# Moving side rows and running rows in fifths instead of whole tiles in a four-layer graph network

**Profiler page.** How to read it: one execution, slowest core, us unless ns; L and a number is a source line. 1 busy time by engine, 2 the same in 40 slices (tenths; PEclk the granted TensorE clock), 3 DMA queues, 4 the chain that set the end, 5 groups by cost and what they waited for, 6 DMA issues and landing times.

```text
span 19439.2 us, 125968 instructions
## 1 busy us (share of the span) xinstructions
PE 4708.0 (24%) x20806; PEld 3707.9 (19%) x20806; DVE 7124.8 (37%) x16320; ACT 1018.8 (5%) x4397; POOL 13144.4 (68%) x13050
## 2 busy tenths in 40 slices
PE   3222122211666666666510000000032000000002
PEld 2100000000565655666410000000021000000001
DVE  5444444443333433433331111111123444444444
ACT  0000000000000000000000000000021000000000
POOL 4666666766666666666657777777755666666664
PEclk7555555555555555555555555555566555555555
DMA  2222222221333333333211111111123333333331
GB/s 71 79 68 70 68 67 70 68 69 54 89 93 92 93 92 90 92 93 93 70 41 47 47 46 47 47 47 47 47 84 121 95 97 94 97 95 97 96 95 54
DMA packets 1464730, 1467.46 MB, mean 75 GB/s; under 512 B 727134, under 2 KB 1226293, under 8 KB 1464536
## 3 DMA queue, kind: packets, MB, share of 16 engines
q1 hardware_dynamic: 1029704, 830.45, 14.1%
q0 software_dynamic: 416960, 533.81, 10.9%
q10 hardware_dynamic: 18000, 102.41, 1.3%
HBM read 863.04 MB, written 602.69 MB: 75 GB/s over the span
## 4 chain that ended last, share of the span: by engine, by line
issue 31%; another core or an unknown queue 18%; DVE 18%; POOL 17%; PE 9%; DVEq 2%; DMA 2%; ACT 1%; SPq 0%; POOLq 0%; ACTq 0%
POOL gat L643 17%; PE pair L1011 3%; DVE oh_lo L1294 2%; DVE prod L1306 2%; DVE oh_hi L1296 2%; PE bank L1000 1%; DVE cur L1391 1%; DVE run_sb L1661 1%; DVE ar L1684 1%; DVE ag_idx L1310 1%; DMA gat<-tab_t,gi 1%; PE bank L988 1%; PE bank L1002 1%; DVE run_sb L1693 1%
## 5 line engine op out<-in xcount | busy, mean ns | idle before, releaser
L643 POOL DMA_INDIRECT gat<-tab_b,gi x3125 | 3136.0, 1004 | 1577.0 <-issue 1003.5
L600 POOL DMA_INDIRECT perm<-at,ag_idx x3125 | 3141.0, 1005 | 1544.5 <-issue 923.0
L643 POOL DMA_INDIRECT gat<-tab_x,gi x3125 | 3306.4, 1058 | 1188.4 <-issue 1188.1
L643 POOL DMA_INDIRECT gat<-tab_t,gi x3125 | 3029.5, 969 | 1382.4 <-issue 890.0
L1032 PE MATMUL pair<-ident,tails 128*64 128x128 f32 (+1 forms) x20 | 4.9, 421 | 8809.5 <-DVE tails L1474 4434.2
L1011 PE MATMUL pair<-blk,ohb 128*128 128x65 f32 x7500 | 1765.5, 422 | 12.2 <-DVE ohb L1416 12.1
L1032 PEld LDWEIGHTS pair<-ident,tails 128*64 128x64 f32 (+1 forms) x20 | 3.1, 169 | 8811.2 <-DVE tails L1474 4435.0
L1584 DVE TENSOR_TENSOR run_sb<-p,gat 128x320 f32<-128x320 f32 x625 | 316.9, 507 | 3703.6 <-DMA gat<-tab_x,gi 3698.1
L1011 PEld LDWEIGHTS pair<-blk,ohb 128*128 128x128 f32 x7500 | 1645.9, 329 | 87.8 <-DVE ohb L1416 14.1
L961 PE MATMUL bank<-oh_s,lo_bf 128*128 128x490 bf16 x625 | 368.1, 589 | 3188.9 <-DVE prod L1306 2575.4
L1290 DVE TENSOR_TENSOR oh_s<-iota_bf,st_sh 128x490 bf16<-128x490 bf16 x625 | 418.2, 669 | 1779.5 <-remote 1346.2
(11 more groups left out here) (283 smaller groups left out, 9855.6 us busy)
## 6 DMA issues: line engine op xcount, KB each, us to landing
edge<-start_rows SPq DMA_DIRECT2D x250, 800.0 KB
run<-run_sb SPq DMA_DIRECT2D x250, 800.0 KB
blk<-perm SPq DMA_DIRECT2D x750, 165.0 KB
run<-run_sb SPq DMA_DIRECT2D x125, 900.0 KB
at<-in_edge_attr SPq DMA_DIRECT2D x625, 160.0 KB
start_rows<-zeros ACTq DMA_DIRECT2D x125, 800.0 KB
tab_t<-trow SPq DMA_DIRECT2D x98, 512.0 KB
perm<-at,ag_idx POOLq DMA_INDIRECT x3125
```

The costliest lines, as they stand in the source:

```text
L600: pool.indirect_dma_start(perm_d, rows(perm_d, ag_idx[tp][:, k, s:s + 1]), at[tp][:, s, k, :], None).then_inc(a_sc[tp], 16)
L643: pool.indirect_dma_start(gat[:, k, s, 0:width], None, table, rows(table, gi[tp][:, s, k:k + 1])).then_inc(g_in[k], 16)
```

**Old kernel.**

| what | before |
|---|---|
| median time | 19429.03 us |
| profiled execution, own time | 19440.95 us |
| its span | 19439.2 us |
| POOL busy | 13144.4 us (68%) |
| DVE busy | 7124.8 us (37%) |
| PE busy | 4708.0 us (24%) |
| ACT busy | 1018.8 us (5%) |
| q1 (SyncE's and ScalarE's DMAs) | 1029704 packets, 830.45 MB, 14.1% of 16 engines' span |
| q0 (GpSimd's indirect DMAs) | 416960 packets, 533.81 MB, 10.9% |

**Task.**

```python
# pass b: layer 0, maximum over the edges of a node of a two-layer MLP
h   = relu(concatenate([x[dst], x[src] - x[dst]]) @ W1 + b1)
out = segment_max(h @ W2 + b2, dst, num_segments=n)
# layer 1 needs sums of edge_attr by source; they are formed beside pass b
sums = segment_sum(edge_attr, src, num_segments=n)
# pass c: layer 2, sum of gathered rows
msg_sum = segment_sum(feature[src], dst, num_segments=n)
# pass d: layer 3, attention with a softmax over the edges of a node
kw = typed_head_linear(k[src], rel_att, etype)
qw = typed_head_linear(q[dst], rel_att, etype)
m  = typed_head_linear(v[src], rel_msg, etype)
a  = (kw * qw).sum(-1) * rel_pri[:, etype].T / sqrt_d
ex = exp(a - segment_max(a, dst)[dst])
alpha = ex / segment_sum(ex, dst)[dst]
h  = segment_sum(m * alpha[:, :, None], dst)
# after each of the four layers: x = layernorm(x + layer(x))
```

**Modification.** Each load of a tile's side rows and each store of a tile's running rows becomes five DMAs, one for each of the five chains of a partition. A fifth of the load and a fifth of the store go out behind each group of the tile in work, the last two both behind step 3 (`min(s, KS - 2)`). The waits of VectorE and GpSimd count five times as many increments, and the count for loads and that for stores become two functions. The block loads of pass b keep their place ahead of the loads and stores in `body`. The pass that gathers, and what is computed, stay as they are.

```diff
-        def sides(n, t, tp):
-            return 16 * n * tiles_of(tp) + t * 8 + (16 if tp == 0 else 8)
+        def sides_loaded(n, t, tp):
+            return 16 * SUB * n * tiles_of(tp) + t * (8 * SUB) + (16 * SUB if tp == 0 else 8 * SUB)
+
+        def runs_stored(n, t, tp):
+            return 16 + 16 * SUB * n * tiles_of(tp) + t * (8 * SUB) - (0 if tp == 0 else 8 * SUB)
...
-                def load(t, tp):
-                    sp.dma_start(edge0[tp][:].rearrange("p s k f -> p s (k f)"),
-                                 chains(starts_d)[:, :, bass.ds(t * (KS * F), KS * F)]).then_inc(e_in[tp], 16)
-
-                def store(t, tp):
-                    sp.dma_start(chains(run_d)[:, :, bass.ds(t * (KS * width), KS * width)],
-                                 run_view(tp, width).rearrange("p s k f -> p s (k f)")).then_inc(r_out[tp], 16)
+                def load(t, tp, s):
+                    sp.dma_start(edge0[tp][:, s].rearrange("p k f -> p (k f)"),
+                                 chains(starts_d)[:, s, bass.ds(t * (KS * F), KS * F)]).then_inc(e_in[tp], 16)
+
+                def store(t, tp, s):
+                    sp.dma_start(chains(run_d)[:, s, bass.ds(t * (KS * width), KS * width)],
+                                 run_view(tp, width)[:, s].rearrange("p k f -> p (k f)")).then_inc(r_out[tp], 16)
 
                 def body(t, tp):
                     if c == "b":
                         for i in range(PER):
                             sp.wait_ge(p_mm, t * PER + (i - PER + 1))
                             load_block(t * PER + i, i)
-                    if with_side:
-                        sp.wait_ge(side_done, t * KS)
-                        load(t + 1, 1 - tp)
-                    sp.wait_ge(run_done, t * KS)
-                    store(t - 1, 1 - tp)
+                    for s in range(SUB):
+                        step = min(s, KS - 2)
+                        if with_side:
+                            sp.wait_ge(side_done, t * KS + step)
+                            load(t + 1, 1 - tp, s)
+                        sp.wait_ge(run_done, t * KS + step)
+                        store(t - 1, 1 - tp, s)
...
-                    sp.wait_ge(r_out[tp], 16 + 16 * ("bcd".index(c) + 1) * tiles_of(tp))
+                    sp.wait_ge(r_out[tp], 16 + 16 * SUB * ("bcd".index(c) + 1) * tiles_of(tp))
...
             def phase_b(t, tp, first):
                 v.wait_ge(b_st, t * 2 + 2)
-                v.wait_ge(e_in[tp], sides(0, t, tp))
+                v.wait_ge(e_in[tp], sides_loaded(0, t, tp))
```

More of the change, by code:

```diff
@@ L490, in body @@
                             load_block(t * PER + i, i)
-                    if with_side:
-                        sp.wait_ge(side_done, t * KS)
-                        load(t + 1, 1 - tp)
-                    sp.wait_ge(run_done, t * KS)
-                    store(t - 1, 1 - tp)
+                    for s in range(SUB):
[5 more added lines that the diff above has]
+                        store(t - 1, 1 - tp, s)
                 if with_side:
-                    load(0, 0)
-                    load(1, 1)
+                    for tp in range(2):
+                        for s in range(SUB):
+                            load(tp, tp, s)
                 if c == "b":
@@ L511, in edge_io @@
                 sp.wait_ge(run_done, (T - 1) * KS)
-                store(T - 2, 1)
+                for s in range(SUB):
+                    store(T - 2, 1, s)
                 sp.wait_ge(run_done, T * KS)
-                store(T - 1, 0)
+                for s in range(SUB):
+                    store(T - 1, 0, s)
                 for tp in range(2):
-                    sp.wait_ge(r_out[tp], 16 + 16 * ("bcd".index(c) + 1) * tiles_of(tp))
+                    sp.wait_ge(r_out[tp], 16 + 16 * SUB * ("bcd".index(c) + 1) * tiles_of(tp))
             sp.wait_ge(a_st, 3 * (T + 1))
@@ L649, in node_rows @@
                 for tp in range(2):
-                    pool.wait_ge(r_out[tp], 16 + 16 * (n + 1) * tiles_of(tp))
+                    pool.wait_ge(r_out[tp], 16 + 16 * SUB * (n + 1) * tiles_of(tp))
                 for s in range(SUB):
@@ L669, in _ @@
             for tp in range(2):
-                pool.wait_ge(e_in[tp], 16 * tiles_of(tp))
+                pool.wait_ge(e_in[tp], 16 * SUB * tiles_of(tp))
             for b in range(NBAT):
@@ L1398, in run_max @@
                 if k == 0:
-                    v.wait_ge(r_out[tp], sides(0, t, tp))
+                    v.wait_ge(r_out[tp], runs_stored(0, t, tp))
                 v.wait_ge(b_msg, n + 1)
@@ L1575, in phase_c @@
                 v.wait_ge(c_st, t * 2 + 2)
-                v.wait_ge(r_out[tp], sides(1, t, tp))
+                v.wait_ge(r_out[tp], runs_stored(1, t, tp))
                 for k in range(KS):
@@ L1664, in phase_d @@
                 v.wait_ge(d_st, t * 2 + 2)
-                v.wait_ge(e_in[tp], sides(1, t, tp))
-                v.wait_ge(r_out[tp], sides(2, t, tp))
+                v.wait_ge(e_in[tp], sides_loaded(1, t, tp))
+                v.wait_ge(r_out[tp], runs_stored(2, t, tp))
                 for k in range(KS):
```

**Forecast.** GpSimd's issue of gathers was taken to bound the three passes. The terms -20 us for b, 0 for c, -200 for d and +50 for more DMAs gave -170 us: 19260 us, range 18950 to 19600.

**Outcome.** Change in run time: +0.16%.

The kernel after the change takes 19475.0 us (median of 21 runs) where the kernel before takes 19447.4 us (21 runs) on the same chip: a ratio of 1.0016, with an interval of 1.0010 to 1.0023. It is slower by 28 us, where 170 us less were forecast.

The account below looks back on a forecast made before the run.

Parts of the forecast that it names:

- GpSimd's issue bounds the three passes.: Passes b, c, d: a gather takes about 0.95 us, the next follows after 0.3 us; some 31 us per tile at least.
- Whole-tile bursts make gathers land late; that is 40% of GpSimd's 492 us of waits in pass d, and 200 us come back.: Pass d: late gathers from whole-tile load and store cause about 40% of GpSimd's 492.4 us waits; about 200 us come back.
- Five times as many DMAs cost 50 us.: Whole kernel: five times as many DMAs on the ring add 50 us.
- Pass b trades one burst for another, -20 us.: Pass b: the load-and-store burst is spread, but six block loads, about 1 MB, go out in one bunch; -20 us.
- The other side: late blocks in b and stretched gathers in c, 19750 us.: Late block 0 holds pass b some 3 us per tile, c's gathers stretch, d regains nothing: 19750 us; slower 0.32.

**Why the prediction was wrong.**

It forecast 170 us less; the kernel became 0.16% slower (ratio 1.0016, interval 1.0010 to 1.0023). By pass it counted -20, 0 and -200 us and 50 us for more DMAs; the passes measured -22, -10 and +63 us. The time does lie in the stated range of 18950 to 19600 us, but only because that range takes in no change at all; no change within 0.2% had a chance of 0.13.

The main cause lies in pass d, the attention pass with gathers of 512 B rows. With both transfers in fifths it lasts 4474.1 instead of 4410.7 us, because GpSimd waits longer, ahead of its gathers, for VectorE's accumulation: 1437.7 instead of 1382.4 us of idle time. With the fifths in pass d alone the kernel was 0.30% slower (1.0018 to 1.0041), with them in the other two passes alone 0.12% faster (0.9979 to 0.9996).

- **"GpSimd's issue bounds the three passes."** Right in pass c, where it waits for nothing: 4358.2 to 4348.3 us. In pass d some 430 us of its waits come on top.
- **"Whole-tile bursts make gathers land late; that is 40% of GpSimd's 492 us of waits in pass d, and 200 us come back."** This step failed. The bursts do delay gathers: the last gather of a step had landed within 3.70 us in 95% of the steps before and within 1.66 us after. But that lateness was not what GpSimd mostly waited for. Of its 429.4 us of waits (gaps of over 0.6 us, less the usual 0.3 us) only 26.9 us stood behind a step in which VectorE's chain, once its gathers were there, ran at its usual pace, and the change brought that down to 0.3 us. The other 402.5 us stood behind steps in which the chain itself was slow, and they grew to 485.6 us. With nearly all bytes of SyncE left out of pass d, the pass took 4485.9 us, longer than the 4443.5 us with whole tiles on the same chip, and GpSimd waited 594.9 us for releases, against 509.9 us. The 200 us were never there to be had.
- **"Five times as many DMAs cost 50 us."** Something was lost, but not by the number of DMAs. Left at one small load and one small store per tile, pass d was about as long as with ten DMAs (4485.9 and 4493.3 us). With all five fifths sent together where the whole tile went out, it took 4489.8 us, against 4493.3 us with one behind each group. So neither the number of DMAs nor their place is the cause.
- **"Pass b trades one burst for another, -20 us."** The size came out: 4711.8 to 4689.9 us. The six block loads now go out in 16.42 instead of 33.16 us. (The last fifth waits for the tile's third step, `t * KS + 3`, and not for its fourth.) The first block comes in time for the most part: in the whole pass VectorE's idle time ahead of the instruction that reads a block grew from 6.5 to 29.7 us, TensorE's from 12.2 to 63.7 us. VectorE waits 89.3 us in all, in 95 waits, for side rows. Why it ends at -22 us is not known: GpSimd's waits fell by 135 us (573.5 to 438.2 us), and gaps that nothing visible ended grew by 110 us (1003.5 to 1113.5 us).
- **"The other side: late blocks in b and stretched gathers in c, 19750 us."** Its loss didn't come: b and c both gained, though the gathers of c did stretch a little (3306.4 to 3315.6 us). The case for "slower" was set in the wrong pass.

What sets pass d is a cycle. After some 20 to 30 gathers at one per 1.25 us the signals between engines, and between two instructions of VectorE, take 1 to 3 us instead of 0.1 us, for some 15 us. VectorE falls behind, GpSimd stands still for some 5 us, and the signals are quick again. That the way the gathers are issued has a part in it is shown: with a small fill of 168 ns ahead of each group of five gathers, and a wait for its end, GpSimd had 105 us more work and pass d was not longer but 21 us shorter (4472.7 against 4493.3 us, one execution each, on two chips). Its waits for the accumulation fell from 421.5 to 46.2 us, and the steps with a slow chain from 193 to 102. An unbroken run of gathers isn't enough, though. In pass c GpSimd waits for nothing that the profile shows, at 256 B rows and one gather per 1.39 us on average. VectorE has far less to do there, and the signal from its accumulation to its next product never took over 0.19 us, in 624 steps. The Trainium skill, "Advanced Engine Details and Errata", section "Network/Comms", gives 50 to 100 ns for a sequencer to read a semaphore. The quick signals of the trace, of which such a reading can only be a part, lie just above that (0.11 us at 17037 us, between the instruction that opens a score, L1696, and the one that takes its maximum, L1701), and the slow ones (2.97 us at 17044 us) are nothing that this sentence covers.

With both transfers whole the cycle is broken up a little. Only 29 steps came 25 to 29 gathers after GpSimd's last gap, and 48% of these were slow; after the change it was 83 steps, and 96% of them, and with nearly no bytes 82 steps, and 95%. With the stores alone in fifths the kernel was 0.27% slower and with the loads alone 0.24%, each about as much as with both in fifths (0.30%), so it seems to take both whole transfers. The Trainium skill, "DMA: Bandwidth & Descriptors", section "Queues, rings and completion order", says that each DMA engine takes turns between the queues that have work for it. That agrees with gathers that land late in a burst (95% within 3.70 us, within 1.66 us in fifths). It doesn't foresee that the pass is shorter with them.

What stays open: why the signals get slow, since no record of the trace shows what holds them, and how whole transfers break up the cycle. Late landings alone are not enough. With a whole-tile store added beside the fifths the last gathers landed late again (95% within 3.25 us), and pass d stayed at 4493.4 us. What goes with the shorter pass are short stops of GpSimd of 0.60 to 0.95 us, 61 and 57 of them in the two kernels with whole tiles in pass d and 4 to 27 in the others but the one with the fill, which puts a stop of 0.94 us ahead of nearly every group. So it is shown that the shorter pass goes with both whole transfers, and that bytes, count and place of the fifths don't explain it. That the short stops are the reason is only argued.

**What to carry to other kernels.**

Before spreading a burst, look at what stands ahead of the bounding engine's waits step by step: a wait "for VectorE" can come from late data or from a chain that is slow by itself, and only the first is cured by smoother transfers. The quickest test is a run with the bytes taken out. It shows what smoother transfers could give at most; here it was less than nothing. Where an engine issues many small gathers without a pause and then waits for some microseconds at regular distances, its average pace is set by the cycle, and work added to it can be free. And compare such small effects by the medians of many executions: the one that is profiled can be the quickest of eleven.

**What the runs showed of the hardware.**

- Signals between instructions are quick (0.11 us) or, in stretches of some 15 us, slow (1 to 3 us), between two instructions of VectorE as well as from VectorE to other engines. In pass d there are some 80 to 95 such stretches, one in about 50 us. They come as well when SyncE moves nearly nothing, and the slow steps were halved (193 to 102) when GpSimd made a short stop ahead of each five gathers. In pass c, with gathers of 256 B rows, the one signal of this kind stayed at 0.19 us or less.
- Whole-tile transfers of 800 and 900 KB delay the landing of gathers in flight: 95% of the last gathers of a step had landed within 3.70 us with them and within 1.66 us with fifths.
- With one more 900 KB store per tile GpSimd's 3125 gather instructions took 3056.2 instead of 3031.4 us. The two runs are from two chips, and in pass b, where the kernels are alike, they differ by 6.4 us.
- In the timeline of pass d most issues of a fifth took 0.35 or 0.70 us of SyncE's time, where a whole-tile load took 0.56 us. Splitting costs SyncE time, which it has to spare.
